# Six fused stages on one core: each stage's end now also prepares the next stage's first half

**Profile.** The page is one execution under the profiler, slowest core; times in us unless marked ns, Lnnn a source line. Parts: engine busy times, 40 slices in busy tenths (PEclk is TensorE's granted clock), DMA queues, the critical chain, the costliest instruction groups (busy, mean ns, idle before and its releaser), DMA issues. The chain is left out here.

```text
span 1633.2 us, 24954 instructions
## 1 busy us (share of the span) xinstructions
PE 1549.8 (95%) x8874; PEld 1267.6 (78%) x8874; DVE 950.0 (58%) x2457; ACT 648.7 (40%) x1297; POOL 287.4 (18%) x326
## 2 busy tenths in 40 slices
PE   7899987978988999999999999999999999999799
PEld 6675543566867888888888888888888888888687
DVE  6667777466354656556556556565565565655652
ACT  2135665322313444534434434344344343443241
POOL 3203432130210211201202102012021020120120
PEclk9999997989999999999999999999999999999999
DMA  3256664112020101101101011011010010100021
GB/s 97 60 161 169 192 193 125 65 46 84 1 67 25 52 14 39 51 0 51 39 13 51 15 37 51 0 51 39 13 51 24 27 51 1 50 13 1 2 83 52
DMA packets 79319, 88.14 MB, mean 54 GB/s; under 512 B 16328, under 2 KB 49360, under 8 KB 79264
## 3 DMA queue, kind: packets, MB, share of 16 engines
q1 hardware_dynamic: 79264, 87.42, 18.3%
HBM read 68.04 MB, written 19.23 MB: 53 GB/s over the span
## 5 line engine op out<-in xcount | busy, mean ns | idle before, releaser
L900 POOL TENSOR_TENSOR wide_wo_lo<-wide_stage_o,wide_wo_hi 128x1024 fp32r<-128x1024 f32 x16 | 38.3, 2394 | 728.8 <-ACT wide_wo_hi L896 728.8
L57 PE MATMUL psum<-wide_wv_hi,xt_hi 128*128 128x256 f32 x512 | 146.0, 285 | 1.2 <-DVE wide_v_lo L1014 1.2
L739 ACT ACTIVATE wide_probs<-wide_probs,wide_shift 128x128 f32<-128x128 f32 (+3 forms) x256 | 140.8, 553 | 6.3 <-DVE wide_shift L730 6.3
L58 PE MATMUL psum<-wide_wv_lo,xt_hi 128*128 128x256 f32 x512 | 142.9, 279 | 0.0
L59 PE MATMUL psum<-wide_wv_hi,xt_lo 128*128 128x256 f32 x512 | 142.6, 278 | 0.0
L780 ACT ACTIVATE wide_pt_hi<-psum 128x1280 fp32r<-128x1280 f32 x64 | 79.4, 1241 | 149.3 <-PE psum L773 149.3
L1616 DVE CUSTOM_DVE_ANT_0 alibi_scrap<-psum,alibi_mask 128x512 f32<-128x512 f32 (+3 forms) x256 | 111.2, 487 | 33.7 <-PE psum L1774 33.3
L1007 DVE TENSOR_TENSOR x<-psum,x 128x512 f32<-128x512 f32 x128 | 88.1, 688 | 48.5 <-PE psum L59 44.9
L726 DVE CUSTOM_DVE_ANT_0 wide_probs<-psum,wide_mask 128x128 f32<-128x128 f32 (+3 forms) x256 | 110.4, 488 | 0.0
L1014 DVE TENSOR_TENSOR wide_v_lo<-psum,wide_v_hi 128x256 fp32r<-128x256 f32 x128 | 54.2, 423 | 94.3 <-ACT wide_v_hi L982 94.3
L57 PE MATMUL psum<-wide_wo_hi,wide_o_hi 128*128 128x512 f32 x256 | 107.0, 418 | 1.5 <-DVE wide_o_lo L1014 1.5
(11 more groups left out here) (323 smaller groups left out, 3979.6 us busy)
## 6 DMA issues: line engine op xcount, KB each, us to landing
wide_stage_q<-L_attn_wq SPq DMA_DIRECT2D x32, 256.0 KB, 3.1
wide_stage_k<-L_attn_wkv SPq DMA_DIRECT2D x16, 512.0 KB, 3.9
wide_stage_v<-L_attn_wkv SPq DMA_DIRECT2D x16, 512.0 KB, 3.9
wide_stage_o<-L_attn_wo SPq DMA_DIRECT2D x16, 512.0 KB
alibi_ka<-alibi_k_rows SPq DMA_DIRECT2D x32, 200.0 KB
alibi_qa<-alibi_q_rows SPq DMA_DIRECT2D x32, 192.0 KB
alibi_q_rows<-alibi_q_hi SPq DMA_DIRECT2D x16, 256.0 KB, 3.1
alibi_k_rows<-alibi_k_hi SPq DMA_DIRECT2D x16, 256.0 KB, 3.2
```

Of the source, the lines that this page charges most:

```text
L57: pe.matmul(out, w_hi, x_hi, start=first, stop=False)
L58: pe.matmul(out, w_hi, x_lo, start=False, stop=False)
L739: act.activation(un.probs[:, r, at], un.probs[:, r, at], ACT.Exp, bias=un.shift[:, r, qt:qt + 1], scale=un.scale, accum_out=un.sums[:, r, ...
```

**Timings so far.**

| | value |
|---|---|
| measured time, median of three | 1,638.9 us |
| profiled execution: its own time / its span | 1,634.95 us / 1,633.2 us |
| TensorE (PE) matmul busy | 1,549.8 us, 95% |
| VectorE (DVE), ScalarE (ACT), GpSimd (POOL) busy | 58%, 40%, 18% |
| mean granted TensorE clock | 0.976 |

**Task.**

```python
# x: (2, 512, 512) float32
x = x + 0.5 * lora_ffn(layernorm(x))     # stage ffn_a: base product, 8-expert top-2 router, rank-16 LoRA
x = x + alibi_attn(layernorm(x))         # stage alibi: 32 heads of 16, causal, bias by position
x = x + 0.5 * lora_ffn(layernorm(x))     # stage ffn_c: the weights of ffn_a
x = x + 0.5 * swiglu_ffn(layernorm(x))   # stage ffn_d: w12 (1024, 512), silu(x1) * x2, w3 (512, 512)
x = x + wide_attn(layernorm(x))          # stage wide: 32 heads of 128, causal
x = x + 0.5 * swiglu_ffn(layernorm(x))   # stage ffn_f: the weights of ffn_d
```

**Modification.** A stage now gets its own norm and that of the stage after it. Near its end it loads the next stage's first weights into a tile `nat` that all stages share, GpSimd (VectorE in the wide stage) makes xn of the first four tiles, and TensorE, ScalarE and VectorE turn and split them between the last products. The last one (ffn_a, ffn_c, ffn_d), two (wide) or four (alibi) sums into x are left in PSUM and are added, with their moments, by `rest_dve` at the start of the next stage, which begins with its weights. Semaphores of the next norm are kept over the clearing. In ALiBi, multiplying o by the inverted sums moves to GpSimd (the last two tiles stay on VectorE), its three parts stand in separate steps, o has four buffers and not two, and the reads from DRAM start earlier. The core of the diff:

```diff
+    def end_stage(self):
         self.nc.clear_and_free_semaphores(self.sems)
         self.nc.all_engine_barrier()
-        self.sems = []
+        self.sems, self.kept = self.kept, []
...
+def rest_dve(dve, n):
+    for done, (t, bank, factor) in enumerate(n.rest):
+        x = n.core.x[:, t, :]
+        dve.scalar_tensor_tensor(x, bank, factor, x, ALU.mult, ALU.add).then_inc(n.s_rest, 1)
+    for t in range(n.summed, NT):
+        if t >= NT - len(n.rest):
+            dve.wait_ge(n.s_rest, t - NT + len(n.rest) + 1)
+        moments_dve(dve, n, [t])
+def rstd_pool(pool, n, half):
+    core, cols = n.core, slice(half * TB, half * TB + TB)
+    pool.wait_ge(n.s_mv, TB * (half + 1))
+    pool.tensor_scalar(core.rstd[:, cols], core.mv[:, cols, 1], EPS, None, ALU.add).then_inc(n.s_sum, 1)
+    pool.wait_ge(n.s_sum, half + 1)
+    pool.tensor_tensor(core.rstd[:, cols], core.rstd[:, cols], core.power[:, cols], ALU.pow).then_inc(n.s_rstd, 1)
+def xn_of(engine, n, t):
+    if t % TB == 0:
+        engine.wait_ge(n.s_rstd, t // TB + 1)
+    engine.tensor_scalar(n.xn[t], n.core.x[:, t, :], n.core.mv[:, t, 0:1], n.core.rstd[:, t:t + 1],
+                         ALU.subtract, ALU.mult).then_inc(n.s_xn, 1)
...
+def build(core):
+    norm = None
+    for (make, name, weights, first_loads, more), after in zip(core.stages, core.stages[1:] + [None]):
+        norm = norm or Norm(core, name, NORM_BANKS[name], begun=False)
+        following = after and Norm(core, after[1], NORM_BANKS[after[1]], loads=2)
+        make(core, name, *weights, norm, following, after and after[3], **more)
+        if after:
+            core.end_stage()
+        norm = following
...
+                sp.wait_ge(w.s_t, len(DOWN_PARTS))
+                load_ahead_sp(sp, load_following, following.s_nat)
...
-                moments_ahead_pool(pool, ahead)
+                rstd_pool(pool, following, 0)
+                pool.wait_ge(norm.s_t, NT)
+                for t in FIRST_HALF:
+                    xn_of(pool, following, t)
...
+                following.rest, following.summed = [(NT - 1, y_bank(NT - 1), 0.5)], NT - 2
+                dve.wait_ge(s_out, NT - 1)
...
-                norm_transpose_pe(pe, norm, FIRST_HALF)
+                if not norm.begun:
+                    norm_transpose_pe(pe, norm, FIRST_HALF)
...
+                        if t == TB:
+                            pe.wait_ge(s_down, NT)
+                        if t == TB or t == TB + 1:
+                            norm_transpose_pe(pe, following, FIRST_HALF[2 * (t - TB):2 * (t - TB) + 2])
...
+                        last = n == NT - 1 and out is None
+                        if not last:
+                            dve.wait_ge(s_y, n + 1)
+                            dve.wait_ge(s_xb, n + 1)
+                            dve.scalar_tensor_tensor(core.x[:, n, :], y_bank(n), 0.5, core.x[:, n, :],
                                                      ALU.mult, ALU.add).then_inc(s_out, 1)
-                            if out is None and t >= 1:
-                                dve.wait_ge(s_out, t)
-                                moments_tile_dve(dve, ahead, t - 1)
+                        if out is None:
+                            if n == TB:
+                                dve.wait_ge(s_out, TB)
+                                moments_dve(dve, following, [TB - 1])
+                            elif 1 <= n < TB:
+                                dve.wait_ge(s_out, n)
+                                moments_dve(dve, following, [n - 1])
+                            elif n > TB:
+                                norm_lo_dve(dve, following, {TB + 1: (), TB + 2: (0, 1), TB + 3: (2, 3)}[n])
+                                if n < NT - 1:
+                                    dve.wait_ge(s_out, n)
+                                    moments_dve(dve, following, [n - 1])
                 if out is None:
...
+                        if out is None and t in (TB + 1, TB + 2):
+                            norm_transpose_pe(pe, following, FIRST_HALF[2 * (t - TB - 1):2 * (t - TB - 1) + 2])
...
+LAST = ([s for s in PAIR if s not in NEXT] + [("begin_xn", 0), ("begin_xn", 1), ("out", 4), ("begin_xn", 2), ("begin_xn", 3), ("out", 5), ("begin_xt", 0), ("begin_xt", 1),
+                                               ("out", 6), ("begin_xt", 2), ("begin_xt", 3), ("out", 7)])
...
-SCALED_AT = {10: (0, 1), 12: (2, 3), 14: (4, 5), 15: (6,)}
-INVERTED_AT = {9: (0, 1), 11: (2, 3), 13: (4, 5)}
-READ_AT = {8: (0, 1), 10: (2, 3), 12: (4, 5), 14: (6,)}
+READ_AT = {7: (0, 1), 9: (2, 3), 11: (4,), 12: (5,), 14: (6,)}
+INVERTED_AT = {8: (0, 1), 10: (2, 3), 12: (4,), 13: (5,)}
+MULTIPLIED_AT = {(9, 2): 0, (9, 4): 1, (11, 2): 2, (11, 4): 3, (13, 2): 4, (14, 2): 5}
+HIGH_AT = {(10, 0): 0, (10, 2): 1, (11, 4): 2, (12, 0): 3, (13, 4): 4, (14, 4): 5, (15, 4): 6}
+LOW_AT = {(10, 1): 0, (10, 3): 1, (11, 5): 2, (12, 1): 3, (13, 5): 4, (14, 5): 5, (15, 4): 6}
+O_TILES = 4
+RAW_NEXT = 10
...
+                def multiply(m):
+                    pool.wait_ge(qd.s_inv_in[m % 2], 16 * (m // 2 + 1))
+                    pool.wait_ge(qd.s_o_in[m % O_TILES], 16 * (m // O_TILES + 1))
+                    pool.tensor_tensor(qd.o[:, m % O_TILES, :], qd.o[:, m % O_TILES, :], qd.inv[:, m % 2, :], ALU.mult
+                                       ).then_inc(qd.s_o, 1)
...
+                rstd_pool(pool, following, 0)
+                for w in "qk":
+                    pool.wait_ge(qd.s_made_rows[w], 48 * MADE)
+                for t in FIRST_HALF:
+                    xn_of(pool, following, t)
...
-                scale_values(MADE - 1)
+                dve.wait_ge(s_out, TB)
+                moments_dve(dve, following, [TB - 1])
+                invert_and_multiply(MADE - 1)
                 o_lo(MADE - 1)
-                for t in SECOND_HALF:
-                    residual(t)
-                dve.wait_ge(s_out, NT)
-                moments_tile_dve(dve, ahead, NT - 1)
+                norm_lo_dve(dve, following, FIRST_HALF)
+                following.rest = [(t, y_bank(t), 1.0) for t in SECOND_HALF]
+                following.summed = TB
...
+                pe.wait_ge(s_out, TB)
+                norm_transpose_pe(pe, following, FIRST_HALF)
                 pe.wait_ge(qd.s_o_lo, 8)
                 outputs(SECOND_HALF, (3,), last=True)
```

More of the change, by code:

```diff
@@ L67, in __init__ @@
         self.ctx = ctx
-        self.sems = []
+        self.sems, self.kept, self.stages = [], [], []
+        self.nat = self.sbuf("nat", [P, 4, D])
         self.x = self.sbuf("x", [P, NT, D])
@@ L120, in moments_rstd_pool, with __init__, bank @@
[L120 to L130, removed]
+class Norm:
+    def __init__(self, core, name, banks, begun=True, loads=0):
+        self.core, self.begun, self.banks = core, begun, banks
+        self.xn, self.rest, self.summed = {}, [], 0
+        sem = lambda n: core.sem(f"{name}_norm_s_{n}", kept=begun)
+        self.s_power, self.s_rest = sem("power"), sem("rest")
+        self.s_stats, self.s_mv, self.s_sum, self.s_rstd = sem("stats"), sem("mv"), sem("sum"), sem("rstd")
+        self.s_xn, self.s_t, self.s_hi, self.s_lo = sem("xn"), sem("t"), sem("hi"), sem("lo")
+        self.s_nat = [sem(f"nat{n}") for n in range(loads)]
+    def bank(self, t):
+        return self.core.bank(self.banks[t])
@@ new lines, in moments_dve @@
+def moments_dve(dve, n, tiles):
+    core = n.core
+    for t in tiles:
+        dve.bn_stats(core.stats[:, t, :], core.x[:, t, :]).then_inc(n.s_stats, 1)
+        if t % TB == TB - 1:
+            dve.wait_ge(n.s_stats, t + 1)
+            for done in range(t + 1 - TB, t + 1):
+                dve.bn_aggr(core.mv[:, done, :], core.stats[:, done, :]).then_inc(n.s_mv, 1)
+def rest_dve(dve, n):
[6 more added lines that the diff above has]
+        moments_dve(dve, n, [t])
@@ L158, in moments @@
                 dve.wait_ge(x_ready[t // X_TILES], 16)
-            moments_tile_dve(dve, n.moments, t)
-    if not n.begun:
-        moments(range(0, NT - X_TILES))
+            moments_dve(dve, n, [t])
+    moments(range(0, NT - X_TILES))
     norm_apply_dve(dve, n, FIRST_HALF)
-    if not n.begun:
-        moments(range(NT - X_TILES, NT))
+    moments(range(NT - X_TILES, NT))
 def norm_rstd_pool(pool, n):
-    m = n.moments
     if n.begun:
-        moments_rstd_pool(pool, m, 1, 0)
+        rstd_pool(pool, n, 1)
         return
@@ L175, in norm_rstd_pool @@
     for half in range(B):
-        pool.wait_ge(m.s_mv, TB * (half + 1))
-        moments_rstd_pool(pool, m, half, half)
+        rstd_pool(pool, n, half)
 def norm_apply_dve(dve, n, tiles):
     for t in tiles:
[L182 to L187, removed]
+        xn_of(dve, n, t)
 def norm_transpose_pe(pe, n, tiles=range(NT)):
@@ L238, in weights_load_sp, with load_ahead_sp, lora_first_loads, swiglu_first_loads @@
     with w.core.nc.allow_non_contiguous_dma(reason="biases by column: a few KB"):
-        for (dst, src), loaded in zip(w.loads, w.s_load):
```

(96 more changed lines are left out.)

269 lines of the change are left out of this document (152 added, 117 removed).

**Estimate beforehand.** TensorE, busy in 95% of the span, was taken as the bound. Gains of 25 us idle time and 8 us clock, less 6 us of stalls, made 27, shaded to 24: 1,615 us, range 1,605 to 1,628.

**Effect.** The kernel now needs 0.61% less time.

The changed kernel took 1,625.13 us in the median (1,622.73 to 1,631.95, four runs) beside 1,637.95 us for the kernel before. The ratio is 0.9939 with a 95% interval of 0.9919 to 0.9959: about 10 us faster by the ratio (12.8 by the medians), where 24 were forecast. In a second session it took 1,621.17 us beside 1,635.65 us, ratio 0.9922 (0.9891 to 0.9952). The ratios leave out the one execution that fell in a slower state, one of the kernel before in the session of the last scaling experiments (1,743.12 us, mean granted clock 0.834).

What follows compares the result with a forecast made beforehand.

Steps and rivals of the forecast that it cites:

- the stalls at 6 us: New TensorE waits for GpSimd's tiles: about 3.3 us at stage four's end (ffn_d), 3 us at ALiBi's end.
- GpSimd's tile at 1.5 us: At the stage ends, GpSimd was to take about 1.5 us per 128x512 tile, so two tiles take 3.0 us.
- 25 us of idle time to remove: At the five stage ends, 37.6 us of idle TensorE was to shrink to 12.5 us.
- the 8 us of clock: Half of some 17 us lost to lower TensorE clock at the five stage ends was to be regained.
- The five meetings: At each stage end, engines' meeting (1 us) and first weights' copy and subtraction (1.5 us) stay: 12.5 us in all.
- The term that was left at nothing: In ALiBi, the moved scaling takes VectorE work of under 1 us seven times off; counted as no gain.
- The fear of a slower kernel: ALiBi's score loop held some 2 us in 16 periods, GpSimd's tiles stalling four endings: 1,645 us; slower at 5%.

Runs made afterwards that it cites:

- second profile: Profile of another execution of the changed kernel, run again with no edit; that run's median was 1,621.17 us, ratio 0.9922 to the kernel before.
- first profile: Profile of the changed kernel's longest execution of its first four, 1,631.95 us; the median was 1,625.13 us, ratio 0.9939 to the kernel before.

**Why the prediction was wrong.**

- **Outcome.** 24 us were forecast (1,615 us, range 1,605 to 1,628). The kernel took 1,625.13 us against 1,637.95, ratio 0.9939: faster and inside the range, but by the ratio with only 10 of the 24 us.
- **The main causes.** Most of what was gained came from ALiBi's new scaling: with the old one the changed kernel took 1,630.83 us and not 1,621.17, 9.7 us more. The new stage ends alone gave 4.8 us (1,630.83 beside 1,635.65), because GpSimd makes the first half of normalised x too slowly for the products that are left. With the four tiles on VectorE at the four ends where GpSimd makes them (and, in ffn_d, one set of moments a tile earlier) the kernel took 1,607.13 us where the changed kernel took 1,621.17 us on the same chip, 14.0 us less. With the engine alone moved the ratio to the kernel before was 0.987 (0.9834 to 0.9906), where the changed kernel had 0.9922 (0.9891 to 0.9952), and the trace of its fastest execution put 4.4 of ffn_d's 6.3 us on the engine.
- **The step that failed first: the stalls at 6 us.** The prediction allowed 3.3 us of stall in ffn_d and 3 us in alibi. They and their consequences cost 14 us. In the profiles 9.3 of these are idle time of TensorE and 4.4 are longer busy time, its products at a lower clock; the second figure is the less firm, as busy time differed by more than that between two executions of one kernel. The waits alone were 4.1 us in ffn_d and 3.4 us in alibi in the second profile, not far from the forecast, but there were two more of 1.2 us each in ffn_a and ffn_c that the sum did not have. Behind the wait in ffn_d groups of products stood 1.28 us apart instead of 0.70, and windows of 5 us had a granted clock of 0.54 and 0.66 in the two profiles where they have 1.00 once VectorE makes the tiles. So ffn_d to wide gained nothing (74.7 us before, 74.8 after) and gained 6.3 us once the stall was gone.
- **Behind it: GpSimd's tile at 1.5 us.** The prediction took the 1.5 us of a row with one tensor and one constant. Normalising subtracts and multiplies by per-partition columns and took 2.08 us a tile, 8.3 us for four, against 0.54 us on VectorE. The two tiles that the sum counted in ffn_d took 4.1 us and not 3.0. The Trainium skill's GPSIMD Engine Reference, in its section Engine selection, sends elementwise work to VectorE and calls GpSimd about two times slower for two-input operations, with one-input ones roughly at line rate; here one tensor input with two column operands was 3.8 times slower (2,080 to 544 ns), and the measurement decides.
- **The second step that failed: 25 us of idle time to remove.** The prediction took all 37.6 us of idle time around the five ends and left only 12.5 us standing. But only 22.5 us of it were waits for the normalised tiles; the rest were other waits in the same windows, such as 3.0 us for the wide stage's weight split (3.9 after the change). With the old scaling and the new ends TensorE's idle time fell by 7.2 us (83.4 to 76.2), with 9.9 us of new waits for GpSimd's tiles in it. So about 17 us went (an estimate from these two), and not 25.
- **The third: the 8 us of clock did not come.** The mean granted clock was 0.976 before and after in the two profiled executions, and with the new ends alone TensorE's busy time in the profile was not shorter but 4.2 us longer (1,549.8 to 1,554.0). At the meeting of ffn_c and ffn_d the lower clock vanished; behind alibi and ffn_d it stayed or moved to the new holes. In ALiBi's loop it varies from one execution to the next. With VectorE's tiles the mean clock was 0.982 to 0.988 in four runs, and 0.971 to 0.986 in the four where only the engine was moved, so the ends do not fix it alone.
- **The five meetings were priced right.** 2.5 us each, 12.5 in all, were allowed. TensorE waited 1.3 to 1.5 us at four of them, 0.7 to 1.3 us more before its first product, and 3.9 us in all before the wide stage, about 13 us together.
- **The term that was left at nothing: ALiBi's scaling.** It was worth the 9.7 us above in the changed kernel, and about 5 us by the ratio alone in the kernel before (0.9968), where the loop from first to last copied value took 158.8 us and not 166.0. The prediction judged only the work moved off VectorE, and no gain from that shows: with the multiplications back on VectorE at their new steps the ratio was 0.9926, beside 0.9922. It overlooked that ScalarE waited 5.7 us behind those multiplications with the exponentials queued behind it, and that TensorE waited 16.6 us for exponentials; in the changed kernel this was 6.2 us. Other waits took most of that place in the changed kernel (17.7 us of idle time in the loop beside 18.2), and the loop was shorter at a mean clock of 0.97 in place of 0.91. Which of the separate steps, the four buffers, the earlier reads from DRAM and the moved copies out of PSUM does it stays open.
- **So the errors partly cancelled, and that the time fell inside the range is luck.** The stage ends gave 4.8 us and not 24, and a term that was put at nothing gave most of what was measured. The fear of a slower kernel, by an ALiBi loop held up 2 us in each period, was the wrong way round: the new scaling shortened the loop.

**What to carry to other kernels.**

Before work is put between the last products, compare the time its engine needs for exactly that operation with the time the products leave, and price a stall that opens in a dense stretch with its slow restart: here a wait of about 4 us undid a gain of 6 us. Count as removable only the waits that the change touches, and not all idle time of the windows around them: here 22.5 of 37.6 us. In an in-order queue look at what stands behind a wait: here the exponentials stood behind a copy that waited for a multiplication, and a rearrangement that separated the two gained with either engine multiplying. If a change has two parts, run each alone: the part that looked like a detail was the larger one.

**What the runs showed of the hardware that was not expected.**

- The same normalisation of 128x512 float32 took 2,072 to 2,096 ns on GpSimd at nearly all places and a median of 544 ns on VectorE at most places (826 ns in alibi's second half, while GpSimd was busy too), while VectorE's tensor by tensor operation of that size takes 690 ns. By the Trainium skill's page VectorE: DVE Perf Modes, section Mode 2×_2P, a float32 operation with only one tensor can use both read ports, for two results a cycle, and one with two tensors cannot. The trace agrees in the direction alone: 544 ns is 1.27 times less than 690 ns, and no run here shows which mode was used.
- GpSimd and VectorE were slower beside each other at ALiBi's end: in the first profile VectorE's multiplication took 1.14 us instead of 0.69 us beside one of GpSimd's tiles, and the next tile 2.59 us instead of 2.08 us. The Trainium skill's GPSIMD Engine Reference, section Key points, says that the two share their SBUF interfaces, with contention where a VectorE instruction is in a two-port mode or has two SBUF inputs, as that multiplication has; the trace agrees. How much of the 14 us this is was not tried alone.
- The same kernel has different stretches of low clock in each execution. In the first profile the clock was at 1.2 GHz (granted 0.50) from 265 to 295 us inside ALiBi's loop and the loop took 168.3 us; in the second it took 158.7 us. The four runs with the normalised tiles on VectorE and ffn_d's moments left in place went from 1,603.24 us at a mean clock of 0.986 to 1,622.25 us at 0.971. What decides where the clock stays low stays open.
